# Dealing VectorE's side work unevenly over the units of an attention phase

**Trace summary.** The page is one execution under the profiler, slowest core; times in us unless marked ns, Lnnn a source line. Parts: engine busy times, 40 slices in busy tenths (PEclk is TensorE's granted clock), DMA queues, the critical chain, the costliest instruction groups (busy, mean ns, idle before and its releaser), DMA issues. The chain is left out here.

```text
span 4888.5 us, 106176 instructions
## 1 busy us (share of the span) xinstructions
PE 4668.6 (96%) x41612; PEld 3256.8 (67%) x41612; DVE 3661.0 (75%) x6947; ACT 2855.8 (58%) x5313; POOL 1981.7 (41%) x2479
## 2 busy tenths in 40 slices
PE   6999999999999999999999989999999998999999
PEld 3667666667777777766666656666666666656666
DVE  4988888896666666679998867877787757846555
ACT  3889988989999899888888911111111113122111
POOL 1111111116777777741010057777777771200000
PEclk9999999999999999999999989999999999999999
DMA  2122221111121121211111142222222230132553
GB/s 88 51 65 60 58 65 58 54 43 57 52 57 52 47 55 55 55 48 49 56 51 44 34 109 56 60 48 60 60 52 60 52 51 31 36 117 99 200 201 150
DMA packets 220177, 329.26 MB, mean 67 GB/s; under 512 B 84257, under 2 KB 149025, under 8 KB 216481
## 3 DMA queue, kind: packets, MB, share of 16 engines
q1 hardware_dynamic: 170528, 295.83, 18.6%
q0 software_dynamic: 49152, 26.63, 4.0%
HBM read 201.80 MB, written 103.74 MB: 63 GB/s over the span
## 5 line engine op out<-in xcount | busy, mean ns | idle before, releaser
L473 DVE CUSTOM_DVE_ANT_0 sc<-ps,mb 128x1024 f32<-128x1024 f32 x1024 | 1246.0, 1221 | 485.4 <-PE ps L729 283.1
L386 ACT ACTIVATE pT<-ps 128x512 f32<-128x512 f32 x2048 | 1113.0, 598 | 232.2 <-PE ps L738 228.3
L926 ACT ACTIVATE x_hid<-x_ps,x_b 128x512 f32<-128x512 f32 x512 | 351.0, 687 | 1479.0 <-PE x_ps L917 1478.9
L378 ACT ACTIVATE sc<-sc,top 128x1024 f32<-128x1024 f32 x1024 | 1183.1, 1155 | 47.2 <-DVE top L473 43.4
L738 PEld LDWEIGHTS ps<-ident,sc 128*128 128x128 f32 x8192 | 897.0, 141 | 454.7 <-issue 435.4
L738 PE MATMUL ps<-ident,sc 128*128 128x128 f32 x8192 | 1108.7, 279 | 0.2 <-ACT pT L386 0.2
L1079 POOL DMA_INDIRECT m_G<-tab_scratch,m_arena x768 | 898.9, 1170 | 263.1 <-issue 226.7
L917 PE MATMUL x_ps<-x_xT,x_w 128*128 128x512 f32 x2048 | 926.8, 599 | 19.5 <-PEq L1441 10.5
L935 PE MATMUL x_ps<-x_w,x_hid 128*128 128x256 f32 x4096 | 937.2, 381 | 0.0
L935 PEld LDWEIGHTS x_ps<-x_w,x_hid 128*128 128x128 f32 x4096 | 765.7, 190 | 151.5 <-issue 59.9
L290 POOL TENSOR_SCALAR var<-mv 128x1 f32<-128x1 f32 x256 | 70.0, 274 | 1579.7 <-DVE mv L441 1579.0
(11 more groups left out here) (231 smaller groups left out, 4536.4 us busy)
## 6 DMA issues: line engine op xcount, KB each, us to landing
adjb<-in_adj SPq DMA_DIRECT2D x128, 512.0 KB
early_scratch<-x_y SPq DMA_DIRECT2D x92, 512.0 KB
l_early<-early_scratch SPq DMA_DIRECT2D x23, 2048.0 KB, 8.5
xb<-in_x SPq DMA_DIRECT2D x128, 128.0 KB, 4.0
qd<-qf SPq DMA_DIRECT2D x128, 128.0 KB
x_scratch<-xb SPq DMA_DIRECT2D x128, 128.0 KB
xnT_scratch<-xn2T SPq DMA_DIRECT2D x32, 512.0 KB, 4.7
x_xT<-xnT_scratch SPq DMA_DIRECT2D x32, 512.0 KB, 5.3
```

The source lines that it names most:

```text
L378: act.activation(sc[:, u % SCR, :], sc[:, u % SCR, :], ACT.Exp, bias=top[:, u % 16:u % 16 + 1], scale=-1.0, accum_out=den[:, u % 16:u % 16 ...
L386: act.activation(pT[:, u % PTR, half * 512:half * 512 + 512], ps[:, T0 + half, :], ACT.Copy).then_inc(s_pc, 1)
L473: dve.tensor_tensor_reduce(out=sc[:, u % SCR, :], in0=ps[:, at:at + 2, :].rearrange("p b n -> p (b n)"), in1=mb[:, T % 4, :], scale=1.0, s ...
L926: act.activation(self.hid[:, n % 2, f, :], self.ps[:, f % 2, :], ACT.Gelu, bias=self.b1[:, n % NE, f:f + 1]).then_inc(self.s_act, 1)
```

**Starting point.**

| | us |
|---|---|
| time, median of 3 runs | 4886.45 |
| lowest and highest | 4885.72 and 4892.64 |
| the profiled execution | 4890.24 |
| its span in the profile | 4888.5 |
| TensorE busy, whole span | 4668.6 (96%) |
| VectorE busy, whole span | 3661.0 (75%) |
| ScalarE busy, whole span | 2855.8 (58%) |
| GpSimd busy, whole span | 1981.7 (41%) |

**Task.**

```python
x = x + gnn(layernorm(x), adj, Wq, bq, Wk, bk, Wv, bv, Wo, bo)
x = x + ffn(layernorm(x), W_gat, att_src, att_dst, ..., W1, b1, W2, b2, edge_index)

def gnn(x, adj, ...):
    Q, K, V = proj(Wq, bq), proj(Wk, bk), proj(Wv, bv)     # 16 x 8 heads x 1024 x 32
    scores = where(adj == 0, -inf, Q K^T * SCALE)
    return softmax(scores) V  Wo^T + bo

def ffn(x, ...):
    h = (x @ W_gat).reshape(M, 4, 4)
    a_src, a_dst = (h * att_src).sum(-1), (h * att_dst).sum(-1)
    e = leaky_relu(a_src[src] + a_dst[dst])
    ...                                                     # softmax over dst, sums, top 2 of 4 experts
```

**Patch.** The steps of a tile's edge work are dealt by `SHARES`, in eighths of the tile: two each to units 0, 3 and 7, one each to units 2 and 6, none to 1, 4 and 5. The four operations that make a graph's table coefficients, until now all in unit 5 after the last tile's table, go one each to units 6 and 7 of that tile's turn and 0 and 3 of the next. The search of the buckets begins 16 units into its stage, not 8. The store of the table, and the ends of two loops, move on by one tile.

```diff
--- before.py
+++ after.py
@@ -240,7 +240,7 @@
             for n in range(KQ_LEAD):
                 duplicate(n)
 
-            for T in range(TILES + 6):
+            for T in range(TILES + 7):
                 at = T - EDGE_WORK.index("buckets") * TN
                 if at == 0:
                     load_cells(0)
@@ -263,7 +263,7 @@
                     half = j // 4
                     sp.wait_ge(s_xn2T, j + 1)
                     sp.dma_start(d.xnT[half // 2, :, :, half % 2 * 512:half % 2 * 512 + 512], xn2T[:, half % 2, :, :]).then_inc(s_xnTo[half % 2], 16)
-                j = T - 5
+                j = T - 6
                 if 0 <= j < TILES and j % TN == TN - 1:
                     b = j // TN
                     sp.wait_ge(s_tabs, b + 1)
@@ -509,13 +509,20 @@
                 if t == 0 and b >= 2:
                     dve.wait_ge(s_tabo[b % 2], 16 * (b // 2))
                 dve.tensor_copy(tab[:, b % 2, t, 0:GC], ps[:, B6, 2 * P:2 * P + GC]).then_inc(s_tab, 1)
-                if t == TN - 1:
-                    dve.wait_ge(s_tab, R + 1)
-                    mine = tab[:, b % 2, :, :]
-                    for n in range(2):
-                        link(dve.tensor_tensor(tmp16[:, :, :], mine[:, :, 0:GC], att[:, n, None, :].to_broadcast([P, TN, GC]), ALU.mult))
-                        link(dve.tensor_reduce(mine[:, :, GC + 4 * n:GC + 4 * n + 4], tmp16[:, :, :].rearrange("p t (h e) -> p t h e", h=4),
-                                               AX_X, ALU.add))
+
+            COEFFICIENTS = (6, 7, 8, 11)
+
+            def coefficients(b, step):
+
+                mine, n = tab[:, b % 2, :, :], step // 2
+                if step == 0:
+                    dve.wait_ge(s_tab, TN * (b + 1))
+                if step % 2 == 0:
+                    link(dve.tensor_tensor(tmp16[:, :, :], mine[:, :, 0:GC], att[:, n, None, :].to_broadcast([P, TN, GC]), ALU.mult))
+                else:
+                    link(dve.tensor_reduce(mine[:, :, GC + 4 * n:GC + 4 * n + 4], tmp16[:, :, :].rearrange("p t (h e) -> p t h e", h=4),
+                                           AX_X, ALU.add))
+                if step == 3:
                     dve.sem_inc(s_tabs, 1)
 
             def note_left(step, values):
@@ -621,28 +628,33 @@
                     if step == BSEG_CAP // 4 + 1:
                         dve.sem_inc(s_bucket, 1)
 
+            BUCKET_LAG = 2 * H
+            SHARES = (2, 0, 1, 2, 0, 0, 1, 2)
+
             def edges_within(b, u):
+
                 work = EDGE_WORK[b]
+                u, end = u // H * H + sum(SHARES[:u % H]), u // H * H + sum(SHARES[:u % H + 1])
                 if work == "segments":
-                    first, end = SEGMENTS[b]
+                    first, last = SEGMENTS[b]
                     each = 7 + SEG_CAP // 4
-                    for m in range((end - first) * each * u // 64, (end - first) * each * (u + 1) // 64):
+                    for m in range((last - first) * each * u // 64, (last - first) * each * end // 64):
                         segment_step(first + m // each, m % each)
                 elif work == "rows":
                     each = 2 * len(ROWS) + 17
-                    for m in range(each * u // 64, each * (u + 1) // 64):
+                    for m in range(each * u // 64, each * end // 64):
                         if m < 2 * len(ROWS):
                             merge(ROWS, m)
                         else:
                             place_keys(m - 2 * len(ROWS))
                 elif work == "buckets":
-                    each, turns = 2 + BSEG_CAP // 4, 64 * EDGE_WORK.count("buckets") - H
-                    at = (b - EDGE_WORK.index("buckets")) * 64 + u - H
-                    for m in range(NBSEG * each * max(at, 0) // turns, NBSEG * each * max(at + 1, 0) // turns):
+                    each, turns = 2 + BSEG_CAP // 4, 64 * EDGE_WORK.count("buckets") - BUCKET_LAG
+                    at = (b - EDGE_WORK.index("buckets")) * 64 - BUCKET_LAG
+                    for m in range(NBSEG * each * max(at + u, 0) // turns, NBSEG * each * max(at + end, 0) // turns):
                         bucket_step(m // each, m % each)
                 elif work == "slots":
                     each = 2 * len(MERGES)
-                    for m in range(each * u // 64, each * (u + 1) // 64):
+                    for m in range(each * u // 64, each * end // 64):
                         merge(MERGES, m, bitonic=8)
 
             first_measure(0)
@@ -653,7 +665,7 @@
                 first_measure(j + 1)
                 if j >= 3 and j - 3 < V_LEAD:
                     take_values(j - 3)
-            for T in range(TILES + 5):
+            for T in range(TILES + 6):
                 for k in range(H):
                     u = H * T + k
                     if u < UNITS:
@@ -682,6 +694,10 @@
                             scale_output(T - 1)
                         if 0 <= T - 4 < TILES:
                             take_table(T - 4)
+                    for step, at in enumerate(COEFFICIENTS):
+                        R = T - 4 - at // H
+                        if k == at % H and 0 <= R < TILES and R % TN == TN - 1:
+                            coefficients(R // TN, step)
                     if u < UNITS:
                         edges_within(u // 64, u % 64)
             note_left(0, spare[:, SLOTS:N])
```

**After the run.** Run time stayed within half a per cent, up by 0.35%.

The changed kernel takes 4903.5 us (4902.47 to 4905.92) against 4886.45 us before: a ratio of 1.0035, 95% interval 1.0024 to 1.0045. It is slower by 17 us.

What follows compares the result with a forecast made beforehand. TensorE was taken to bound the attention phase, with VectorE costing time only where a shot's second mask comes late. The terms 8 + 6 + 3 + 6 - 8 - 6 gave 9 us more, 4895 us, between 4869 and 4914 us.

Steps and rivals of the forecast that it cites:

- 0.99 us of room: Unit 0, tile at 610 us: 3.43 us from mask to next scores, less two masks of 1.22 us.
- 0.45 us a tile: Unit 0: two edge steps take 1.4 us against 0.99 us of room, adding about 0.45 us to most tiles.
- 0.8 us a tile: Attention phase: estimated cost per tile after the change, against waits of about 0.54 us a tile before.
- Odd units: Attention phase: VectorE's work after an odd unit runs under the scores, while work after an even unit delays the second mask.
- 8 us over graphs 1 to 4: Graphs 1 to 4: the changed shares add 8 us, from an estimated 0.8 us a tile.
- 6 in graph 0: Graph 0: the changed shares add 6 us, where shares hold more steps.
- 3 in the rows stage: Rows stage: the changed shares add 3 us, where shares hold more steps.
- The bucket term: Bucket search: the changed shares add 6 us.
- The later search: Bucket stage's first window: the later start avoids VectorE's wait for the scatter, minus 8 us.
- The split coefficients: Graphs with edge work: a lump delays a mask 0.6 us, sixteen times at most; splitting it gives minus 6 us.
- The opposite case: Unit 0 has more room, units 2 and 4's waits go, bucket gains hold: about 4868 us; faster by over 0.2%: 0.33.

**Why the prediction was right: unit 0 had room for one step, and was given two.**

The prediction was 4895 us with slower as the likeliest outcome; the kernel took 4903.5 us, inside the range.

**The main cause.** The scores of a shot are read by two masks, and the next scores wait for the second, so work that VectorE does after an even unit delays TensorE once it exceeds the room in that shot. The change put a second edge step in unit 0. Moving that one share to unit 5, with all else as changed, took the kernel from 4903.5 to 4846.8 us, 56.7 us less, and 40.9 us less than the kernel before took beside it. TensorE's waits on masks went from 102.8 to 55.2 us, those behind units 0 and 1, ahead of the scores that follow them, from 79.1 to 24.1 us. TensorE's busy time fell by 9.7 us as well, and why it did is open. Two other hypotheses fell. That the two shares in the odd units 3 and 7 were the main cost: with these spread out to units 1 and 5 and unit 0 left as it was, the kernel took 4923.0 us. That the later search or the split coefficients were: with the shares even and these two kept, it took 4877.3 us. In sum the uneven shares cost 26.2 us (4903.5 against 4877.3), in which unit 0's second step costs 56.7 and the other moves gain 4877.3 - 4846.8 = 30.5 us. Taken in another order, from even shares with only unit 4's share moved to unit 0, the second step cost 45.8 us (4923.0 against 4877.3), so its price hangs on what the other units hold.

**What the step in unit 0 costs.** The prediction read 0.99 us of room from one tile, set two steps at 1.4 us, and put the wait at 0.45 us a tile. In the changed kernel the tile at 617 us has two steps from 618.25 to 619.72 us and TensorE waits 0.45 us behind them. VectorE could have read unit 1's scores at 618.25 us, since a shot makes both units' scores, but it goes through its instructions in program order. The Trainium skill, "PSUM — Partial Sum Buffer", section "Engine vs sequencer instructions", says that VectorE's queue is strictly first in, first out; the trace agrees, the mask starting 0.04 us after the MAX8 ends (619.76 against 619.72 us).

The wait in this tile is below the mean. In graphs 1 to 4 TensorE waited behind units 0 and 1 in 29 of 32 tiles, 19.7 us in all or 0.62 us a tile: 0.44 or 0.45 us in 13 of them, but 1.00 us in the fourth tile of a graph, where unit 0's two shares come to three steps, and 1.19 us in the fifth, where a coefficient operation is added. Behind the other units the waits there went from 16.9 us to none, where the prediction left 0.35 us a tile. Its 0.8 us a tile was thus 0.62 us, with more behind unit 0 and less behind the others.

**Odd units.** The prediction held that work after an odd unit runs under the next scores. For two steps in units 3 and 7 that held well enough: with unit 0 at one share they still had two and the kernel was the fastest measured, 4846.8 us. It did not hold everywhere. Unit 1 already carries the residual: with even shares the first mask after its step started 1.30 to 2.10 us behind its scores in graph 3, and without the step 1.21 us behind them in every tile. And a share is not a whole step: in the fifth tile of graph 3 in the changed kernel unit 7 had three steps, the next tile's first mask started 1.92 us behind its scores rather than 1.42, and TensorE then waited 0.94 us behind units 0 and 1. Taking the steps of units 1 and 4 away, where tile work already stands, and giving them to 3 and 7 is what gained the 30.5 us. TensorE's waits behind units 2 and 3 fell from 50.7 to 21.4 us with it, and those behind units 4 and 5 from 14.5 to 2.1 us; the two moves were not tried apart.

**The sum, term by term.** For the shares the prediction had 8 us over graphs 1 to 4, 6 in graph 0, 3 in the rows stage and 6 over the bucket search, 23 in all. The changed kernel against the one with even shares, from the first mask of a graph to the first of the next, gives 685.6 - 676.9 = 8.7, 179.4 - 175.4 = 4.0, 180.6 - 176.6 = 4.0, and 541.1 - 531.3 = 9.8 us. That the first came out so near is partly luck, since it was made of a wait behind unit 0 that was too small and waits elsewhere that were too large. The bucket term was too small: a step there works on 640 elements and takes 0.82 us, not 0.70 us. Two of them in unit 0 overrun the room by more, and two or three in unit 7 put the next first mask at least 1.52 us behind its scores, not 1.42; TensorE waited 0.82 us or more behind units 0 and 1 in each tile of graphs 13 and 14, not 0.45.

**The later search** was to gain 8 us by sparing VectorE the wait for the scatter. The wait was there, 8.02 us of VectorE and then 2.66 us for the load of the cells, which made 10.8 us of TensorE's, and the first graph of the stage gained 6.5 us with this edit alone in the kernel before. What failed is that the prediction left out the other side: the same steps in fewer units, which took 4.2 us back in the next two graphs. Over the stage TensorE's waits behind units 0 and 1 fell from 11.5 to 1.1 us, and those behind units 2 and 3 rose from 16.6 to 21.9 us. Alone the edit gained 3.6 us (4884.2 against 4887.7), which its interval does not tell from none. Taken at that, this is the largest miss, 4.4 us.

**The split coefficients** were to gain 6 us. The kernel with even shares and both other parts took 6.9 us less than the one with the later search alone (4877.3 against 4884.2 us), roughly, as the intervals of the two runs are wide for that.

That 26.2 - 3.6 - 6.9 = 15.7 us comes near the measured 17 is no check of the parts: they are steps of one chain of runs, from 4887.7 to 4903.5 us. The opposite case, 4868 us if unit 0 had more room than the tile showed, did not come: in graphs 1 to 4 TensorE waited behind it in 29 of 32 tiles. The waits behind units 2 to 7 did shrink, as that case supposed, from 78.4 to 23.8 us in the whole phase.

**What to carry to other kernels.**

When two units share one buffer of scores, the engine that reads them has a slot between the reads and a slot behind them, and they are not worth the same. Work the room of each slot out from the shot-to-shot time of the engine that bounds (here 3.43 us from first mask to next scores, less two masks), and deal to the slots by what is left, not by how little else stands in a slot: unit 0 held nothing else, and yet its 0.99 us took one step and not two. Look at several tiles, and at the ones where shares round up to one step more. Starting a batch of work later spares a wait only as far as the work, packed closer, does not bring the waits back: here 6.5 us gained in one graph, and 4.2 us lost in the next two.
